# A macaron block of two feed-forward layers and linear attention: the steps of all engines in another order, and two small operations of every norm on VectorE

**Trace summary.** How to read it: one execution, slowest core, us unless ns; L and a number is a source line. 1 busy time by engine, 2 the same in 40 slices (tenths; PEclk the granted TensorE clock), 3 DMA queues, 4 the chain that set the end, 5 groups by cost and what they waited for, 6 DMA issues and landing times. The chain is left out here.

```text
span 159.7 us, 3896 instructions; the slowest of 8 cores (158.7 to 159.7 us)
## 1 busy us (share of the span) xinstructions
PE 148.0 (93%) x1464; PEld 137.7 (86%) x1464; DVE 112.5 (70%) x253; ACT 83.6 (52%) x165; POOL 56.6 (35%) x75
## 2 busy tenths in 40 slices
PE   7979889999929999999999999999989999799991
PEld 7968679799719999999999988999979988799990
DVE  1369899979994577777495636293885898675682
ACT  3177798988732362226414255219255922668950
POOL 3123778513274001034110046340139005167642
PEclk9999999999985799999999999999999999999999
DMA  3899700000000000000000000000000000000114
GB/s 76 192 302 274 275 2 6 0 0 4 0 0 0 0 4 0 4 0 0 6 0 4 0 2 4 0 0 4 2 4 0 4 2 0 0 4 0 66 53 149
DMA packets 3186, 5.76 MB, mean 36 GB/s; under 512 B 480, under 2 KB 1760, under 8 KB 3168
## 3 DMA queue, kind: packets, MB, share of 16 engines
q1 hardware_dynamic: 3168, 5.52, 11.9%
HBM read 4.47 MB, written 1.05 MB: 35 GB/s over the span
## 5 line engine op out<-in xcount | busy, mean ns | idle before, releaser
L374 POOL TENSOR_TENSOR yl<-yg,yh 128x512 fp32r<-128x512 f32 (+1 forms) x7 | 7.9, 1130 | 22.1 <-ACT yh L570 21.6
L629 DVE BATCH_NORM_STATS2 bn<-X 128x6 f32<-128x256 f32 x24 | 9.2, 418 | 7.3 <-DMA X<-x 5.8
L397 POOL TENSOR_TENSOR ve<-mv,ln_eps 128x2 f32<-128x2 f32 x10 | 2.4, 241 | 30.2 <-DVE mv L635 30.2
L536 ACT ACTIVATE ex_k<-ring 128x512 f32<-128x512 f32 x8 | 4.7, 594 | 13.6 <-PE ring L801 12.1
L553 ACT ACTIVATE gate<-ring,half_b 128x256 f32<-128x256 f32 x16 | 6.5, 468 | 8.5 <-PE ring L801 8.5
L351 POOL TENSOR_TENSOR X<-X,fout 128x512 f32<-128x512 f32 (+1 forms) x6 | 7.2, 1207 | 10.1 <-issue 7.6
L730 DVE TENSOR_TENSOR at<-ps_qk,dmask 128x512 f32<-128x512 f32 x16 | 10.2, 681 | 0.6 <-PE ps_qk L932 0.5
L399 POOL TENSOR_TENSOR rs<-ve,m_half 128x2 f32<-128x2 f32 x12 | 9.1, 757 | 3.6 <-DVE ve L639 2.9
L410 POOL TENSOR_TENSOR Sd<-S,power 128x260 f32<-128x260 f32 x6 | 4.2, 694 | 17.5 <-DVE S L745 9.0
L709 DVE SCALAR_TENSOR_TENSOR phi_k<-ring,ex_k 128x512 f32<-128x512 f32 x8 | 5.5, 685 | 5.8 <-ACT ex_k L540 5.7
L825 PE MATMUL ps_num<-blank 128*128 128x128 f32 x52 | 8.5, 340 | 1.1 <-DVE blank L585 1.1
(11 more groups left out here) (141 smaller groups left out, 455.7 us busy)
## 6 DMA issues: line engine op xcount, KB each, us to landing
out<-X SPq DMA_DIRECT2D x8, 128.0 KB, 1.9
X<-x SPq DMA_DIRECT2D x3, 256.0 KB, 7.5
phi_k<-w_k SPq DMA_DIRECT2D x1, 512.0 KB, 8.6
phi_q<-w_q SPq DMA_DIRECT2D x1, 512.0 KB, 9.3
qd<-w_v SPq DMA_DIRECT2D x1, 512.0 KB, 11.3
gate<-w_g SPq DMA_DIRECT2D x1, 512.0 KB, 11.8
at<-w_o SPq DMA_DIRECT2D x1, 512.0 KB, 12.4
X<-x SPq DMA_DIRECT2D x2, 128.0 KB, 2.6
```

Source lines behind the costliest of these rows:

```text
L374: eng.tensor_tensor(yl[c % 2][:, d, :], yg[:, d, :], yh[c % 2][:, d, :].bitcast(F32), ALU.subtract).then_inc(s_yl, worth(half))
L536: act.activation(ex[m][:, :, :], tile(m, i)[:, :].rearrange("p (d t) -> p d t", d=2), ACT.Relu, scale=-1.0).then_inc(s_neg[m], 1)
L629: last = dve.bn_stats(bn[:, at_, z, :], X[:, Z * g + z, :])
```

**Starting point.**

| What | Value |
|---|---|
| median of 3 runs | 161.53 us (161.29 to 161.68) |
| the profiled execution | 161.52 us |
| its span, slowest core | 159.7 us (cores: 158.7 to 159.7) |
| granted TensorE clock, mean of this core | 0.978 |
| TensorE (PE) busy | 148.0 us, 93% |
| VectorE (DVE) busy | 112.5 us, 70% |
| ScalarE (ACT) busy | 83.6 us, 52% |
| GpSimd (POOL) busy | 56.6 us, 35% |
| TensorE idle before `ring` until VectorE's `phi_q` | 3.2 us, once |

**Task.**

```python
x = x + 0.5 * ffn(layernorm(x))
x = x + attn(layernorm(x))
x = x + 0.5 * ffn(layernorm(x))

def layernorm(x): return (x - mean(x)) / sqrt(var(x) + 1e-05)

def ffn(x):                        # x_prev: the token before, zeros at the first
    xr = mu_r * x + (1 - mu_r) * x_prev
    xk = mu_k * x + (1 - mu_k) * x_prev
    return sigmoid(xr @ W_r.T) * (square(relu(xk @ W_k.T)) @ W_v.T)

def attn(x):                       # 8 heads of 64
    q, k = elu(x @ W_Q.T) + 1, elu(x @ W_K.T) + 1
    v, gate = x @ W_V.T, sigmoid(x @ W_g_w.T + W_g_b)
    for t in tokens:               # gamma = sigmoid(decay_log), one per head
        S = gamma * S + outer(k[t], v[t]);  z = gamma * z + k[t]
        y[t] = (S.T @ q[t]) / (z @ q[t] + 1e-06) * gate[t]
    return y @ W_O.T
```

**Modification.** The four lists are reordered. Some steps go to another engine: the norms 1, 5, 6 of the feed-forward layers and 2, 3 of attention are made on ScalarE, and low halves of weights and activations and residual additions are dealt out anew between VectorE and GpSimd. In every norm, the variance plus epsilon (`ve`) is now made on VectorE right behind the moments (before: on GpSimd, but for the first norm of each kind), and so is the negated mean (`minus`) where ScalarE makes the norm; GpSimd keeps the power of -0.5 and the product of the two. Two constant tiles and their memsets fall away. The waits on `s_const` go from 11 to 9 everywhere (most of these hunks are left out here).

```diff
 PE_ORDER = """
-warm:1 warm:1 warm:11 warm:3 turn:0 warm:10 ffn_k:0a ffn_k:0b turn:1 ffn_r:0 ffn_v:0a ffn_v:0b turn:2 ffn_k:1 ffn_r:1
-ffn_k:2 ffn_v:1 b_turn:0 turn:3 ffn_r:2 q:0 v:0 v:1 q:1 ffn_v:2 b_turn:1 k:0 k:1 q:2 k:2 v:2 k_turn:0 scores:0 k:3
-ffn_k:3 g:0 q:3 g:1 state:0 numer:0 scores:1 ffn_r:3 y_turn:0 k_turn:1 b_turn:2 k_turn:2 scores:2 numer:1 state:1 g:2
-ffn_v:3 g:3 v:3 q:4 q:5 y_turn:1 scores:3 numer:2 state:2 project:0 v:4 project:1 k:4 b_turn:3 y_turn:2 numer:3 g:4
-k:5 v:5 y_turn:3 k_turn:3 k_turn:4 k:6 v:6 project:2 state:3 state:4 scores:4 q:6 k_turn:5 project:3 q:7 k:7 g:5
-turn:4 scores:5 numer:4 g:6 y_turn:4 numer:5 state:5 scores:6 ffn_k:4 project:4 k_turn:6 turn:5 y_turn:5 scores:7
-numer:6 state:6 v:7 project:5 g:7 y_turn:6 numer:7 ffn_r:4 y_turn:7 turn:6 project:6 project:7 ffn_k:5 ffn_k:6
-ffn_v:4 turn:7 ffn_r:5 ffn_r:6 ffn_v:5 ffn_k:7a ffn_k:7b ffn_v:6 ffn_r:7 ffn_v:7a ffn_v:7b
+warm:11 warm:1 warm:1 warm:3 turn:0 warm:10 ffn_k:0a ffn_k:0b ffn_r:0 ffn_v:0a turn:1 ffn_v:0b turn:2 ffn_k:1 ffn_r:1
+ffn_k:2 b_turn:0 ffn_v:1 turn:3 q:0 k:0 g:0 k:1 q:1 g:1 v:0 b_turn:1 v:1 ffn_r:2 k:2 q:2 ffn_v:2 g:2 scores:0 v:2
+k_turn:0 ffn_k:3 k_turn:1 k:3 g:3 scores:1 state:0 numer:0 ffn_r:3 y_turn:0 ffn_v:3 b_turn:2 q:3 k_turn:2 q:4 k:4
+state:1 scores:2 numer:1 state:2 k_turn:3 project:0 v:3 y_turn:1 q:5 v:4 k:5 scores:3 numer:2 state:3 b_turn:3 g:4
+project:1 scores:4 numer:3 v:5 y_turn:2 q:6 k_turn:4 g:5 q:7 scores:5 numer:4 state:4 y_turn:3 k:6 k:7 turn:4 v:6 g:6
+scores:6 numer:5 y_turn:4 project:2 k_turn:5 project:3 y_turn:5 project:4 k_turn:6 g:7 state:5 scores:7 numer:6
+state:6 project:5 y_turn:6 turn:5 v:7 ffn_k:4 numer:7 project:6 y_turn:7 ffn_r:4 turn:6 project:7 ffn_k:5 ffn_r:5
+ffn_v:4 turn:7 ffn_k:6 ffn_v:5 ffn_r:6 ffn_k:7a ffn_k:7b ffn_v:6 ffn_r:7 ffn_v:7a ffn_v:7b
 """
 ACT_ORDER = """
-rests:0 turned:0 w_high:fk prev_k:0 prev_r:0 w_high:fr relu:0a relu:0b turned:1 prev_k:1 prev_r:1 w_high:q ffn_gate:0
-turned:2 decays:0 prev_k:2 prev_r:2 relu:1 mix_k_high:2 square:1 ffn_gate:1 w_high:v mix_r_high:2 relu:2 w_high:fv
-square:2 turned:3 x_high:0 prev_k:3 ffn_gate:2 prev_r:3 square_high:2 q_neg:0 q_exp:0 values:0 w_high:k values:1
-q_neg:1 mix_r_high:3 q_exp:1 w_high:o x_high:1 k_neg:0 w_high:g k_exp:0 k_neg:1 k_exp:1 mix_k_high:3 q_neg:2 q_exp:2
-k_neg:2 values:2 k_exp:2 k_neg:3 k_exp:3 relu:3 square_high:3 q_neg:3 q_exp:3 gates:0 gates:1 ffn_gate:3 x_high:2
-y_high:0 gates:2 values:3 gates:3 q_neg:4 q_exp:4 q_neg:5 y_high:1 q_exp:5 values:4 k_neg:4 k_exp:4 x_high:3 gates:4
-k_neg:5 k_exp:5 y_high:2 values:5 y_high:3 k_neg:6 k_exp:6 values:6 q_neg:6 q_exp:6 k_neg:7 k_exp:7 q_neg:7 q_exp:7
-gates:5 turned:4 prev_k:4 prev_r:4 mix_r_high:4 mix_k_high:4 y_high:4 gates:6 relu:4 square:4 turned:5 prev_k:5
-y_high:5 prev_r:5 mix_k_high:5 square_high:4 mix_r_high:5 values:7 gates:7 y_high:6 ffn_gate:4 turned:6 y_high:7a
-y_high:7b prev_k:6 prev_r:6 mix_k_high:6 relu:5 mix_r_high:6 square:5 square_high:5 relu:6 turned:7 prev_r:7 prev_k:7
-ffn_gate:5 mix_k_high:7a mix_k_high:7b ffn_gate:6 mix_r_high:7a square_high:6 mix_r_high:7b relu:7a relu:7b
-square_high:7a square:7b square_high:7b ffn_gate:7
+turned:0 rests:0 prev_k:0 w_high:fk prev_r:0 w_high:fr relu:0a relu:0b square:0b norm:1 ffn_gate:0 w_high:k turned:1
+prev_k:1 turned:2 prev_r:1 prev_k:2 prev_r:2 relu:1 mix_k_high:2 w_high:q w_high:v decays:0 ffn_gate:1 relu:2
+x_high:0 square:2 mix_r_high:2 w_high:g turned:3 prev_k:3 q_neg:0 prev_r:3 q_exp:0 k_neg:0 k_exp:0 gates:0 w_high:fv
+mix_r_high:3 k_neg:1 k_exp:1 q_neg:1 mix_k_high:3 q_exp:1 gates:1 w_high:o x_high:1 values:0 values:1 square_high:2
+ffn_gate:2 k_neg:2 k_exp:2 q_neg:2 q_exp:2 values:2 gates:2 relu:3 k_neg:3 k_exp:3 square_high:3 b_norm:2 gates:3
+ffn_gate:3 x_high:2 q_neg:3 q_exp:3 y_high:0 k_neg:4 k_exp:4 q_neg:4 q_exp:4 y_high:1 values:3 values:4 b_norm:3
+k_neg:5 q_neg:5 q_exp:5 k_exp:5 x_high:3 gates:4 values:5 y_high:2 q_neg:6 gates:5 q_exp:6 q_neg:7 q_exp:7 k_neg:6
+k_exp:6 k_neg:7 turned:4 k_exp:7 values:6 prev_r:4 prev_k:4 y_high:3 mix_r_high:4 gates:6 y_high:4 mix_k_high:4
+y_high:5 gates:7 norm:5 turned:5 y_high:6 prev_r:5 prev_k:5 values:7 mix_k_high:5 relu:4 mix_r_high:5 square:4 norm:6
+square_high:4 y_high:7a y_high:7b turned:6 ffn_gate:4 prev_k:6 prev_r:6 relu:5 mix_k_high:6 square:5 square_high:5
+ffn_gate:5 mix_r_high:6 turned:7 prev_k:7 relu:6 mix_k_high:7a prev_r:7 mix_k_high:7b square_high:6 mix_r_high:7a
+mix_r_high:7b relu:7a ffn_gate:6 square:7a relu:7b square_high:7a square:7b square_high:7b ffn_gate:7
 """
 DVE_ORDER = """
-stats:0a stats:0b moments:0 norm:0a norm:0b stats:1 mix_k:0a moments:1 mix_k:0b mix_r:0a mix_r:0b norm:1 square:0a
-stats:2 moments:2 w_low:fr square:0b mix_k:1 norm:2 mix_r:1 stats:3 ffn_out:0a ffn_out:0b moments:3 residual:0a
-residual:0b b_stats:0a mix_k:2 b_stats:0b b_moments:0 mix_k_low:2 mix_r:2 norm:3 b_norm:0 w_low:v ffn_out:1 gammas:0
-x_low:0 b_stats:1 mix_k:3 b_moments:1 mix_r:3 square_low:2 b_norm:1 q_phi:0 w_low:k q_phi:1 mask:0 ffn_out:2 x_low:1
-mix_r_low:3 k_phi:0 powers:0 k_phi:1 mask:1 q_phi:2 b_stats:2 k_phi:2 k_decay:0 b_moments:2 k_phi:3 square:3 b_norm:2
-w_low:o masked:0 q_phi:3 outputs:0 s_add:0 masked:1 k_decay:1 q_decay:1 gated:0 x_low:2 k_decay:2 outputs:1 s_add:1
-square_low:3 q_decay:2 ffn_out:3 b_stats:3 b_moments:3 masked:2 y_low:0 q_decay:3 gated:1 q_phi:4 q_phi:5 q_decay:4
-outputs:2 s_add:2 b_norm:3 b_residual:0 masked:3 b_residual:1 gated:2 k_phi:4 x_low:3 stats:4 outputs:3 k_phi:5
-gated:3 k_decay:3 k_decay:4 moments:4 k_phi:6 b_residual:2 s_add:3 k_decay:5 s_add:4 norm:4 q_phi:6 b_residual:3
-stats:5 masked:4 q_phi:7 k_phi:7 outputs:4 masked:5 moments:5 gated:4 mix_k:4 mix_r:4 norm:5 masked:6 outputs:5
-s_add:5 k_decay:6 gated:5 mix_k:5 b_residual:4 mix_r:5 y_low:5 masked:7 mix_k_low:5 mix_r_low:5 s_add:6 outputs:6
-b_residual:5 stats:6 moments:6 gated:6 norm:6 outputs:7 square_low:4 gated:7a gated:7b b_residual:6 mix_k:6 mix_r:6
-b_residual:7 stats:7a stats:7b moments:7 norm:7a norm:7b square:6 ffn_out:4 mix_r:7a mix_k:7a mix_k:7b mix_k_low:7a
-mix_r:7b mix_r_low:7a square:7a ffn_out:5 square_low:7a mix_r_low:7b residual:5 ffn_out:6 square_low:7b ffn_out:7a
-ffn_out:7b residual:7b
+stats:0a stats:0b moments:0 norm:0a norm:0b mix_k:0a mix_k:0b stats:1 mix_r:0a moments:1 mix_r:0b square:0a stats:2
+moments:2 norm:2 w_low:fk ffn_out:0a residual:0a ffn_out:0b mix_k:1 b_stats:0a b_stats:0b mix_r:1 mix_k:2 b_moments:0
+stats:3 square:1 mix_r:2 b_norm:0 moments:3 norm:3 w_low:q x_low:0 ffn_out:1 w_low:g mix_k:3 mix_r:3 b_stats:1
+q_phi:0 b_moments:1 k_phi:0 b_norm:1 k_phi:1 q_phi:1 mix_r_low:2 w_low:fr gammas:0 w_low:o x_low:1 mix_k_low:3
+k_phi:2 mix_r_low:3 mask:0 ffn_out:2 mask:1 q_phi:2 masked:0 k_decay:0 residual:2 powers:0 k_decay:1 b_stats:2
+square:3 b_moments:2 k_phi:3 s_add:0 outputs:0 ffn_out:3 gated:0 x_low:2 residual:3 b_stats:3 q_phi:3 masked:1
+k_decay:2 k_phi:4 b_moments:3 q_phi:4 outputs:1 s_add:1 q_decay:3 b_residual:0 s_add:2 k_decay:3 masked:2 gated:1
+q_phi:5 outputs:2 k_phi:5 masked:3 s_add:3 x_low:3 b_residual:1 stats:4 gated:2 y_low:2 masked:4 outputs:3 moments:4
+q_phi:6 k_decay:4 norm:4 q_phi:7 s_add:4 gated:3 k_phi:6 masked:5 k_phi:7 outputs:4 mix_k:4 y_low:3 mix_r:4 gated:4
+outputs:5 masked:6 b_residual:2 q_decay:7 k_decay:5 b_residual:3 stats:5 gated:5 moments:5 s_add:5 b_residual:4
+k_decay:6 outputs:6 s_add:6 masked:7 gated:6 b_residual:5 stats:6 moments:6 mix_k:5 mix_r:5 y_low:6 outputs:7
+mix_k_low:5 b_residual:6 gated:7a gated:7b y_low:7a stats:7a b_residual:7 stats:7b mix_k:6 moments:7 mix_r:6
+mix_k_low:6 norm:7a norm:7b ffn_out:4 residual:4 mix_k:7a square:6 mix_k:7b mix_r:7a mix_r:7b ffn_out:5 square_low:6
+mix_r_low:7b square_low:7a ffn_out:6 square_low:7b residual:6 ffn_out:7a ffn_out:7b residual:7b
 """
 POOL_ORDER = """
-rstd:0 rstd:1 rstd:2 w_low:q rstd:3 w_low:fk b_rstd:0 mix_r_low:2 residual:1 b_rstd:1 w_low:fv residual:2 mix_k_low:3
-w_low:g b_rstd:2 q_decay:0 s_decay:1 s_decay:2 residual:3 b_rstd:3 y_low:1 y_low:2 q_decay:5 y_low:3 s_decay:3
-s_decay:4 rstd:4 q_decay:6 s_decay:5 rstd:5 mix_k_low:4 y_low:4 q_decay:7 mix_r_low:4 s_decay:6 rstd:6 y_low:6
-y_low:7a y_low:7b mix_k_low:6 rstd:7 square_low:5 mix_r_low:6 residual:4 mix_k_low:7b square_low:6 residual:6
-residual:7a
+rstd:0 rstd:1 rstd:2 residual:0b w_low:k b_rstd:0 mix_k_low:2 rstd:3 residual:1 w_low:v b_rstd:1 w_low:fv
+square_low:2 b_rstd:2 q_decay:0 square_low:3 q_decay:1 q_decay:2 s_decay:1 b_rstd:3 y_low:0 s_decay:2 q_decay:4
+y_low:1 q_decay:5 s_decay:3 q_decay:6 s_decay:4 rstd:4 s_decay:5 y_low:4 mix_k_low:4 y_low:5 mix_r_low:4 rstd:5
+s_decay:6 rstd:6 y_low:7b square_low:4 mix_r_low:5 rstd:7 square_low:5 mix_r_low:6 mix_k_low:7a mix_k_low:7b
+mix_r_low:7a residual:5 residual:7a
 """
@@ -151,9 +150,7 @@
         rest = sb("rest", [P, 2 * KT])
         restr, restk = rest[:, 0:KT], rest[:, KT:2 * KT]
         gammas = sb("gammas", [P, H + PT])
-        ln_eps = sb("ln_eps", [P, Z])
```

(25 more changed lines are left out.)

**Forecast.** TensorE was taken to bound the kernel, busy for 148.0 of 159.7 us. From 161.5 us, 6.1 us of hole and slow clock came off and 2.0 us of losses were added: 157.4 us, range 154.3 to 161.8 us.

**Effect.** The edit cost 5.6% of the run time.

The changed kernel takes 170.15 us (median of 4 runs, 169.83 to 170.69), the kernel before 161.41 us beside it (4 runs). The ratio is 1.056, with a 95% interval of 1.051 to 1.061: slower by 5.6%. The forecast was 157.4 us. In 5 of 43 executions of the five kernels told here that else run at the upper clock (the kernel before among them), two to four of the eight cores showed a mean clock of only 0.81 to 0.92, and the comparisons leave those executions out.

The account below looks back on a forecast made before the run.

Parts of the forecast that it names:

- The hole of 3.2 us and the slow clock of 2.9 us should mostly go: TensorE's wait for the q feature step behind VectorE's decay-mask scans, and the half clock just after: 6.1 us won back.
- I take back 1 us: Both decay masks and an ffn output now precede the q feature step on VectorE: 1 us lost.
- VectorE is also fuller in the first 45 us: More weight halves on VectorE in the first 45 us: another 1 us lost.
- it can only win back idle time or clock: Whole kernel: TensorE is busy 148.0 of 159.7 us and no product is taken away, so only these can be gained.
- the strongest way to the other side: Denser first third reopens a hole over 3 us, half clock behind, plus a small hole: 162.8 us; chance of slower 0.17.

**Why the prediction was wrong.**

**Main cause.** The changed kernel is slower because TensorE's clock falls to 0.81 of its full rate about 16 us into the program and stays there to the end. What brings that about is 1.56 us in which TensorE stands idle between its blank warm-up products (multiplications of zeros) and its first real ones; before, that was 0.51 to 1.28 us. The idle time is longer because ScalarE's list now begins with the copy of the first transposes, so that its table load of 1.28 us comes behind them, at 8.1 us, and not at 0.7 us, where it cost nothing. With the load left late and the stretch filled by six more blank products the changed kernel took 154.01 us, at clock 1.00; with the load early and the stretch opened again by six fewer it took 169.32 us, at a mean clock of 0.83. The lower clock therefore costs 170.15 - 154.01 = 16.1 us of this kernel. Why an idle stretch at that place lowers it is not shown.

**"The hole of 3.2 us and the slow clock of 2.9 us should mostly go."** Right. TensorE no longer waits for the q feature step, no stretch is at half clock, and no mask scan takes over 423 ns where one had taken 2497. In the changed kernel with the stretch filled, TensorE is busy for 39.98 of 40 us between 20 and 60 us; before, for 36.17, part of them at half clock.

**"I take back 1 us".** The prediction let TensorE wait 1 us for the q feature step, since both decay masks now stand ahead of it on VectorE. Too careful: in the changed kernel with ScalarE's first two steps swapped back, TensorE waits for nothing there and is busy for all 20 us between 40 and 60 us. **"VectorE is also fuller in the first 45 us" and "another 1 us lost".** About right in size: between 12 and 20 us TensorE has 1.6 us idle in that kernel, in one hole until VectorE's `mix_k`, against 0.7 us before. Left out of the sum was a gain late in the program: between 60 and 140 us TensorE was idle for 1.6 us before and is for 0.1 us in the changed kernel with the stretch filled.

**The sum.** 161.5 - 6.1 + 2.0 = 157.4 us. At the full clock the change measured 154.0 us, and 152.8 us with the early table load, both just under the lower end of the range (154.3 us). So the order itself is worth 7.4 to 8.7 us against the 4.1 us of the sum; of the difference, 2.5 us are the 1 us for the masks and the late gain of 1.5 us.

**The step that failed** is the first: "it can only win back idle time or clock", since the change takes no product away. It took the length of a product as given. The rows showed a clock of 0.5 behind a hole, and that was used; that the clock might settle lower for the whole program was in no term. The same 1464 matmuls kept TensorE busy for 161.9 us where they had taken 148.0. That the kernel might get slower was given 0.17, and the strongest way to the other side (a new hole with a half clock behind it, 162.8 us) named a local loss only. The lists were read around the large hole; the swap at the head of ScalarE's list, with the table load that hangs on its first instruction, was not followed to TensorE's first real product.

**What the Trainium skill says of it.** The Trainium skill, "TensorE: Matmul & The Clock Gate", Part 1, "Seeing it yourself", describes a third state of 13/16 of the clock, a limiter of peak current, which takes a die within about 5 to 20 us of a third core starting dense matmuls and holds while the load lasts, and which zeros do not set off. The 0.81 here and its hold to the end agree; its start lies about at the near end of that time, 3.9 us after the first real product on core 0 of the changed kernel (11.83 to about 15.7 us) and 5.4 us in the kernel with the stretch opened again (9.29 to about 14.7 us). It differs in that eight cores with dense real products ran at 1.00 for over 140 us in the kernel with the stretch filled, and in the kernel before but for one hole: here the load alone did not bring it; how the load starts decided. It did not always take a whole die either: two cores of a die stayed at 0.999 and 0.995 in one execution.

**Epsilon and the negated mean on VectorE.** Their own effect was not measured alone. `ve` takes 168 ns on VectorE, TensorE waits for no norm, and the lower clock comes with epsilon on GpSimd too (the front of the changed lists on the kernel before took 179.09 us), so they are not what brought the lower clock.

**What to carry to other kernels.**

When every product of a kernel gets longer by one factor, look at the granted clock before the order. An order is not only a matter of waits: how a program passes from warm-up to real products can set the clock for the rest of it, so the idle time ahead of the first real product belongs among the things compared in the two lists, on all cores. Follow the first instruction of ScalarE, since its table load comes with it: put a small step with an early input first. Where the first real operands come late, lengthen the warm-up until it reaches them.

**What the runs showed of the hardware.**

- Idle time of TensorE between blank and first real products, and the clock after: 0.14 to 0.23 us (two kernels), 1.00; 0.51 to 1.28 us (the kernel before and two others), no 0.81; 1.48 to 1.57 us (three kernels), 0.81; all this in the profiled executions. Where between 1.28 and 1.48 us it turns, or whether the spread over the cores counts as well (0.51 to 1.28 us on different cores in one run, but the same 1.56 us on all six that can be compared), was not tried. An even spread as such is harmless: 0.22 to 0.23 us on all eight cores went with 1.00.
- Idle time as such does not do it. With ScalarE's first steps swapped back, TensorE is idle for 1.66 us again from 15.6 to 17.3 us, between real products, at clock 1.00 before and after; and a hole of 3.2 or 4.0 us halves the clock for 3.4 to 6.8 us, part of it still inside the hole, after which it is 1.00 again. What makes the first start different, and that it is current, is not shown by any run here.
- In all 14 executions of the three kernels with the long stretch the clock fell on at least six cores. It did not always fall on whole dies: in the profiled run with the stretch opened again, the four cores of one die and two of the other fell, and the last two of that die stayed at 0.999 and 0.995; with the front of the changed lists on the kernel before, two cores of one die stayed at 0.97 to 0.99 in two of five executions. And in the profiled run of the changed kernel two cores were at 0.81 from 4.9 us on, before this idle stretch, so the long stretch is not the only way into this clock; the other was not looked into.
- In the kernel before a scan of VectorE that took 408 ns in the median took 2497 ns beside a piece of GpSimd of 2.46 us. In the changed kernel, where that piece is on VectorE, the eight scans take 401 to 423 ns. That fits the GpSimd piece as the cause of the long scan, but it was not tried alone.
